# A fused two-layer decoder kernel: the context's high parts all on ScalarE, and the convolution's layer norm read from PSUM in four banks

## What was changed

In the attention of both layers GpSimd no longer casts. ScalarE makes all four high parts of the second half, right after the even head's exponentials at `t` = 4 (before, chunks 0 and 1, after the odd head's). GpSimd makes the four low parts before the odd head's low probabilities of `t` = 4, where before they stood behind them. In the convolution stage the transposes go to four banks, VectorE reads the statistics and the values from PSUM without the copy to `y`, and transposes back, values and the first queries are interleaved with the norm; the queries use two banks where they had four, and their first half starts when four blocks of x are split. All other edits follow from the counts of semaphores (`ln_y` is no longer raised by the convolution's eight norms).

```diff
             def half_lo(n, c, i):
 
-                if c >= 2 and i == 1:
-                    wait_apart(pool, A.half_own, 2 * n + c - 1)
-                else:
-                    wait_apart(pool, A.half_hi, 6 * n + 4 * i + c + 1)
+                wait_apart(pool, A.half_hi, 8 * n + 4 * i + c + 1)
                 src, hi, lo = half_part(c, i)
                 nc.gpsimd.tensor_tensor(lo, src, hi, ALU.subtract).then_inc(A.half_lo, 1)
-
-            def half_own(n, c):
-
-                wait_apart(pool, A.late_b, 16 * (n + 1))
-                src, hi, _ = half_part(c, 1)
-                nc.gpsimd.tensor_copy(hi, src).then_inc(A.half_own, 1)
...
                     for t in range(PAIRS):
                         if t == 4 and not last:
-                            half_own(b + (NB - 1) * L, 2)
-                            half_own(b + (NB - 1) * L, 3)
+                            for c in range(C):
+                                half_lo(b + (NB - 1) * L, c, 1)
                         odd_probs_lo(L, b, t)
...
-                        if t == 4 and not last:
-                            for c in range(C):
-                                half_lo(b + (NB - 1) * L, c, 1)
...
                         even_probs(b, t)
+                        if t == 4 and not last:
+                            for c in range(C):
+                                half_hi(L, b + 1, c, 1)
...
-                        if t in (2, 4) and not last:
-                            half_hi(L, b + 1, 0, t // 2 - 1)
-                            half_hi(L, b + 1, 1, t // 2 - 1)
+                        if t == 2 and not last:
+                            half_hi(L, b + 1, 0, 0)
+                            half_hi(L, b + 1, 1, 0)
...
-            for b in range(NB):
-                if b in (2, 4):
-                    values_hi(0, 0, 3 + b // 2)
-                act.wait_ge(ln_in, LN_CONV + b + 1)
-                wait(act, ln_x, LN_CONV + b - 1)
-                nc.scalar.activation(y[:, b % 2, :], ln_bank[b % 2][0:T, :], ACT.Copy).then_inc(ln_y, 1)
...
+            def conv_norm(b):
+                dve.wait_ge(ln_in, LN_CONV + b + 1)
+                norm_stats(LN_CONV + b, b % 2, conv_bank[b % 4][0:T, :])
+
+            def conv_apply(b):
+                norm_apply(LN_CONV + b, b % 2, conv_bank[b % 4][0:T, :], b)
+
+            conv_norm(0)
+            for b in range(1, NB):
+                conv_norm(b)
+                conv_apply(b - 1)
+                if b == 2:
+                    values_lo(0, 0, 4)
+                if b == 5:
+                    values_lo(0, 0, 5)
+                if b >= 3:
+                    transposed_lo(LN_CONV + b - 3, b - 3)
...
+            pe.wait_ge(conv_done, C * (NB + 1))
+            for b in range(4):
+                conv_transposed(b)
+            values(0, 0, 4)
+            transpose_x(LN_CONV, 0)
+            conv_transposed(4)
...
+            for u in range(2 * C):
+                if u % C == 0:
+                    pe.wait_ge(tx_lo, LN_CONV + NB // 2 * (1 + u // C))
+                query(0, wqo, u)
+                if u < 3:
+                    transpose_x(LN_CONV + 5 + u, 5 + u)
```

More of the change, by code:

```diff
@@ L233, in decoder_kernel @@
         bank4 = [t[:, i:i + KA] for i in (0, KA) for t in psS]
+        conv_bank = [psO[:, :], psJ[:, :], psT[:, 0:KA], psT[:, KA:2 * KA]]
         def tx_at(n):
-            return (bank4[2 + n % 2] if n // NB == LN_FFN0 // NB else bank4[n % 4])[:, 0:C * T]
+            if n // NB == LN_CONV // NB:
+                return bank4[n % 2 * 2][:, 0:C * T]
+            if n // NB == LN_FFN0 // NB:
+                return bank4[2 + n % 2][:, 0:C * T]
+            return bank4[n % 4][:, 0:C * T]
+        q_bank = [bank4[1], bank4[3]]
         nraw = psS[0][0:T, KEYS + 2 * T:KEYS + 2 * T + 2]
@@ L260, in sems @@
             return namedtuple("Sems", names)(*[sem(prefix + n) for n in names.split()])
-        A = sems("att_", "ctx_in0 ctx_in1 more_in late_a late_b ctx_hi ctx_even ctx_odd half_hi half_own half_lo k_mm k_hi k_lo kd_out0 kd_out1 ks_in0 ks_in1 ks_in2 ks_in3 v_mm v_hi v_lo "
+        A = sems("att_", "ctx_in0 ctx_in1 more_in late_a late_b ctx_hi ctx_even ctx_odd half_hi half_lo k_mm k_hi k_lo kd_out0 kd_out1 ks_in0 ks_in1 ks_in2 ks_in3 v_mm v_hi v_lo "
                          "q_mm q_hi q_lo q_out0 q_out1 qs_in0 qs_in1 qs_in2 qs_in3 s_mm maxed nm_hi nm t_mm rows_set st_mm exped pt_hi lo_even lo_odd pv_mm "
@@ L590, in shift, with add_bias @@
                   .then_inc(A.shift, 1)
[L592 to L596, removed]
+            def add_bias(L, b, n, done):
+                if not (isinstance(n, int) and n == NB):
+                    wait_apart(pool, ln_y, n - NB)
+                nc.gpsimd.tensor_tensor(resid[:, 0, :], x_res[:, b, :], rows[:, :], ALU.add).then_inc(done, 1)
             def split_ffn0(n):
@@ L614, in batch @@
                                 half_lo(b + (NB - 1) * L, c, 0)
-                        if t == 4 and not last:
-                            for c in range(C):
-                                half_lo(b + (NB - 1) * L, c, 1)
                         if t == 6:
-                            add_bias(L, b, None, base + b, A.resid_done)
+                            add_bias(L, b, base + b, A.resid_done)
                         if L == 0 and last and t - 1 in FFN0_AT:
@@ L778, in half_hi @@
                 else:
-                    act.wait_ge(A.late_a, 16 * (n + 1))
+                    act.wait_ge((A.late_a, A.late_b)[i], 16 * (n + 1))
                 if c == 0:
@@ L783, in half_hi, with query_hi @@
                 nc.scalar.activation(hi, src, ACT.Copy).then_inc(A.half_hi, 1)
[L785 to L796, removed]
+            def query_hi(L, u):
+                n = 2 * C * L + u
+                act.wait_ge(A.q_mm, n + 1)
+                if u >= 2:
+                    act.wait_ge((A.q_out0, A.q_out1)[u % 2], 16 * (n // 2))
+                dst, src = qst[:, u % 2, 0, :], q_bank[u % 2][:, 0:HALF]
+                if L == 0:
+                    nc.scalar.activation(dst, src, ACT.Identity, bias=col("bq", u % C)).then_inc(A.q_hi, 1)
+                else:
+                    nc.scalar.activation(dst, src, ACT.Copy).then_inc(A.q_hi, 1)
             def keys_hi(L, b, g, i):
@@ L937, in _ @@
                 values_hi(0, 0, j)
-            for b in range(NB):
-                if b in (2, 4):
-                    values_hi(0, 0, 3 + b // 2)
-                act.wait_ge(ln_in, LN_CONV + b + 1)
-                wait(act, ln_x, LN_CONV + b - 1)
-                nc.scalar.activation(y[:, b % 2, :], ln_bank[b % 2][0:T, :], ACT.Copy).then_inc(ln_y, 1)
-            for b in range(NB):
+            values_hi(0, 0, 4)
+            transposed_hi(LN_CONV, 0)
+            transposed_hi(LN_CONV + 1, 1)
+            values_hi(0, 0, 5)
+            for b in range(2, 5):
                 transposed_hi(LN_CONV + b, b)
             act.wait_ge(A.mask_out, 16)
-            queries_hi(0)
+            for u in range(2 * C):
+                query_hi(0, u)
+                if u < 3:
+                    transposed_hi(LN_CONV + 5 + u, 5 + u)
             for i in range(2):
@@ L1076, in _ @@
                 values_hi(1, 0, j)
-            queries_hi(1)
+            for u in range(2 * C):
+                query_hi(1, u)
             for i in range(2):
@@ L1185, in keys_lo, with query_lo @@
                     nc.vector.tensor_tensor(lo, psJ[:, 0:kn], hi, ALU.subtract).then_inc(A.k_lo, 1)
[L1187 to L1195, removed]
+            def query_lo(L, u):
+                dve.wait_ge(A.q_hi, 2 * C * L + u + 1)
+                hi, lo, src = qst[:, u % 2, 0, :], qst[:, u % 2, 1, :], q_bank[u % 2][:, 0:HALF]
+                if L == 0:
+                    nc.vector.scalar_tensor_tensor(lo, src, col("bq", u % C), hi, ALU.add, ALU.subtract)\
+                      .then_inc(A.q_lo, 1)
+                else:
+                    nc.vector.tensor_tensor(lo, src, hi, ALU.subtract).then_inc(A.q_lo, 1)
             def values_lo(L, b, j):
@@ L1262, in add_residual @@
                     nc.vector.tensor_tensor(y[:, 0, :], psO[0:T, 0:D], resid[:, 0, :], ALU.add).then_inc(ln_y, 1)
-                    dve.wait_ge(ln_y, base + b + 1)
+                    dve.wait_ge(ln_y, base - NB + b + 1)
                 def batch(b, last, first=False):
@@ L1390, in _ @@
             values_lo(0, 0, 3)
[L1391 to L1401, removed]
+            def conv_norm(b):
[13 more added lines that the diff above has]
+                    transposed_lo(LN_CONV + b - 3, b - 3)
+            conv_apply(NB - 1)
+            transposed_lo(LN_CONV + 5, 5)
+            for u in range(2 * C):
+                query_lo(0, u)
+                if u < 2:
+                    transposed_lo(LN_CONV + 6 + u, 6 + u)
             for i in range(2):
@@ L1413, in norm @@
                 nc.vector.tensor_tensor(y[:, s, :], src, other, ALU.add).then_inc(ln_y, 1)
-                dve.wait_ge(ln_y, n + 1)
```

(53 more changed lines are left out.)

## The program it belongs to

```python
# x (8, 100, 512), context (8, 722, 512), 16 heads of 32
x = layernorm(x + causal_conv(x) * x)                 # decaying taps over the 8 blocks
x = layernorm(x + cross_attention(x, context, Wq, Wk, Wv, Wo, biases))
x = layernorm(x + low_rank_ffn(x))
x = layernorm(x + retention(x))
x = layernorm(x + cross_attention(x, context, ..., pad_mask))
x = layernorm(x + gated_ternary_ffn(x))
```

## Baseline

| what | value |
|---|---|
| the profiled execution's own time | 2373.31 us |
| span of its profile | 2371.5 us |
| granted TensorE clock, mean of the span | 0.937 |
| TensorE busy | 2140.3 us, 90% |
| VectorE busy | 1048.1 us, 44% |
| ScalarE busy | 960.9 us, 41% |
| GpSimd busy | 803.0 us, 34% |

### One profiled run, no edit

The page is one execution under the profiler, slowest core; times in us unless marked ns, Lnnn a source line. Parts: engine busy times, 40 slices in busy tenths (PEclk is TensorE's granted clock), DMA queues, the critical chain, the costliest instruction groups (busy, mean ns, idle before and its releaser), DMA issues.

```text
span 2371.5 us, 36464 instructions
## 1 busy us (share of the span) xinstructions
PE 2140.3 (90%) x12528; PEld 1972.1 (83%) x12528; DVE 1048.1 (44%) x1707; ACT 960.9 (41%) x1667; POOL 803.0 (34%) x665
## 2 busy tenths in 40 slices
PE   5799999999878797789999999979999999999997
PEld 4788878888767676778788888869999999999987
DVE  7455656556555486346555556646500003000032
ACT  3355545455552354255554555532222223111141
POOL 0334333234445433343323333222222222222234
PEclk9899999999779787999999999979999999999999
DMA  4455445445311100464544554311111111111123
GB/s 162 126 151 143 129 130 152 116 131 141 116 57 32 47 0 18 138 174 123 152 132 116 143 150 122 106 47 60 62 63 59 56 61 62 62 61 54 62 73 98
DMA packets 131162, 230.57 MB, mean 97 GB/s; under 512 B 40024, under 2 KB 84312, under 8 KB 130968
## 3 DMA queue, kind: packets, MB, share of 16 engines
q1 hardware_dynamic: 131096, 229.71, 33.4%
HBM read 174.12 MB, written 55.53 MB: 97 GB/s over the span
## 4 chain that ended last, share of the span: by engine, by line
PE 55%; DVE 4%; POOL 3%; ACT 3%; issue 2%; DMA 1%; SPq 0%; POOLq 0%; DVEq 0%; ACTq 0%
PE psS L319 11%; PE psS L321 11%; PE psS L320 11%; PE psO L1736 3%; PE psJ L319 2%; PE psJ L320 2%; PE psJ L321 2%; PE psT L319 2%; PE psT L320 2%; PE psT L321 2%; PE psS L1695 1%; PE psT L1722 1%; POOL cT_lo L544 1%; PE psO L319 1%; PE psS L1722 1%
## 5 line engine op out<-in xcount | busy, mean ns | idle before, releaser
L741 POOL TENSOR_TENSOR fw_lo<-raw,fw_hi 128x1024 fp32r<-128x1024 f32 x96 | 236.5, 2464 | 550.3 <-ACT fw_hi L1019 550.3
L319 PE MATMUL psS<-hid_hi,fw_hi 128*128 128x400 f32 x1152 | 397.8, 345 | 3.5 <-DVE hid_lo L1622 3.0
L321 PE MATMUL psS<-hid_hi,fw_lo 128*128 128x400 f32 x1152 | 398.9, 346 | 0.0
L320 PE MATMUL psS<-hid_lo,fw_hi 128*128 128x400 f32 x1152 | 398.5, 346 | 0.0
L556 POOL TENSOR_TENSOR pT<-p,pT 128x600 fp32r<-128x600 f32 x128 | 188.7, 1474 | 608.5 <-ACT pT L837 607.2
L1213 DVE TENSOR_REDUCE psS<-psS 100x1 f32<-100x722 f32 x256 | 234.7, 917 | 228.3 <-PE psS L1695 227.9
L319 PE MATMUL psJ<-cT_hi,wk_hi 128*128 128x362 f32 (+1 forms) x512 | 191.5, 374 | 92.3 <-POOL cT_lo L544 53.5
L1622 DVE TENSOR_TENSOR hid_lo<-h_act,hid_hi 128x800 fp32r<-128x800 f32 x32 | 38.9, 1281 | 530.1 <-ACT hid_hi L1108 530.1
L319 PEld LDWEIGHTS psS<-hid_hi,fw_hi 128*128 128x128 f32 x1152 | 217.1, 188 | 7.1 <-DVE hid_lo L1622 4.7
L321 PEld LDWEIGHTS psS<-hid_hi,fw_lo 128*128 128x128 f32 x1152 | 218.4, 190 | 0.0
L320 PEld LDWEIGHTS psS<-hid_lo,fw_hi 128*128 128x128 f32 x1152 | 217.0, 188 | 0.0
(11 more groups left out here) (306 smaller groups left out, 4530.5 us busy)
## 6 DMA issues: line engine op xcount, KB each, us to landing
kS<-k_parts SPq DMA_DIRECT2D x384, 180.5 KB
raw<-ffn_dram SPq DMA_DIRECT2D x96, 512.0 KB, 3.4
k_parts<-kst SPq DMA_DIRECT2D x64, 362.0 KB, 3.3
k_parts<-kst SPq DMA_DIRECT2D x64, 360.0 KB, 2.9
ctx_raw<-ctxT_dram SPq DMA_DIRECT2D x32, 361.0 KB, 3.8
qS<-q_parts SPq DMA_DIRECT2D x192, 50.0 KB, 2.5
q_parts<-qst SPq DMA_DIRECT2D x16, 400.0 KB, 2.7
ctx_late<-ctxT_dram SPq DMA_DIRECT2D x14, 362.0 KB, 4.4
```

The source lines that it names most:

```text
L319: nc.tensor.matmul(out, st[0], mv_[0], start=first, stop=False)
L320: nc.tensor.matmul(out, st[0], mv_[1], start=False, stop=False)
L321: return nc.tensor.matmul(out, st[1], mv_[0], start=False, stop=last)
L741: nc.gpsimd.tensor_tensor(fw.lo[:, e, :], raw[:, e, :], fw.hi[:, e, :], ALU.subtract)\
```

## Forecast, written ahead of the run

TensorE was taken to bound the attention, busy 65.39 us of a 71.00 us batch. From 2371 us, less 52 (gap), 33 (clock) and 6 (convolution's stage), it forecast 2280 us, range 2262 to 2315.

## On the chip

New time over old: 0.961, so faster.

The changed kernel takes 2281.01 us (median of 4 runs, 2276.53 to 2287.18) beside 2374.13 us for the kernel before (4 runs, 2369.63 to 2378.52): a ratio of 0.961, 95% interval 0.9578 to 0.9641, 93 us less. The profiled execution took 2281.1 us, its span is 2279.3 us, and its granted clock is 0.956 where it was 0.937.

What follows compares the result with a forecast made beforehand.

Steps and rivals of the forecast that it cites:

- The gap and where it came from: Attention, 14 batches preparing a next context: TensorE's 3.7 us wait for GpSimd's low parts closes, saving 52 us.
- The clock: Attention, same 14 batches: without the gap the granted clock no longer falls from it, giving back 33 us, at most 39.
- The convolution's stage: Norm loses ScalarE's copy and overlaps the transposes; first query's product starts sooner, partly taken back: 6 us, an estimate.
- The way to the other side: Attention: ScalarE's four casts overrun their 2.34 us or wait for the late context transfer; gap and clock fall return, 2375 us.

## Afterwards

### Why the prediction was right

2280 us was forecast and 2281.01 measured. The mechanism stands, and the three terms, 52, 33 and 6 us, were of the right size: 50 to 55, 28 to 32 and 7 to 9 us by the runs. That the total came within 1 us is partly luck, since the forecast counted from 2371 us and 91 us down, where the kernel before has 2374.13 and 93 us were saved.

**The gap and where it came from.** It was said that TensorE bounds the attention and stands still for 3.7 us in each of 14 batches, since GpSimd idles for the odd head's probabilities before it makes the low parts that TensorE waits for. This is the main cause of the result: the attention's part of the change alone saved 86.0 us (2289.90 against 2375.91). The waits of TensorE for these low parts fell from 53.5 us to 3.3, so the 14 gaps were 50.2 us. The timing came out as forecast. The first two low parts were to start at 271.86 and end at about 273.7; this place lies 82.14 us earlier in the trace of after (the keys' product just ahead starts at 189.82 there and at 271.96 before), so at 189.72 and about 191.6. They started at 189.71 and ended at 191.62, ahead of the product at 193.11.

What closes the gap is the order of the work and not who casts. With every cast left on ScalarE and the low parts put back behind the odd head's, the kernel took 2371.44 us and the gap was 3.72 us again; with the low parts ahead and two casts given back to GpSimd it took 2282.43 us, the whole gain. The prediction named both in one breath ("GpSimd can start low parts where its casts stood") and gave the removal of GpSimd's casts a share that it doesn't have. Taking them off without moving the low parts only made GpSimd idle 3.86 us instead of 2.99 ahead of the same wait. The prediction put ScalarE's four casts into its idle 2.34 us, but did not say that the gain hangs on this: its casts of chunks 0 and 1 now come ahead of the odd head's exponentials. Before, they started at 275.48, when TensorE was already waiting, so that GpSimd's new order alone would have left an estimated 2.4 of the 3.72 us. No run tried it.

**The clock.** 33 us were counted for a granted clock that the gap brings down: 0.96 in a batch of 71 us, 2.8 us lost at most, 39 us in 14 batches, and less since smaller waits stay. The batch went from 70.57 to 64.57 us, 2.28 us more than the idle time, 32 us in 14 batches. That the idle time lowers the clock is shown by itself: with the gap filled by 20 unread matmuls and the low parts as late as before, the kernel took 27.8 us less (2348.12 against 2375.91), the product behind ran in 0.43 us instead of 0.64, and the five products after it in 0.33 us instead of 0.50. The reason given for 33 instead of 39 was wrong, though: the granted clock of a batch is 1.00 after, so the smaller waits cost no clock. A clock of 0.96 for 71 us is 5.7 us at the lower of the two levels, 1.2 GHz. The Trainium skill, "TensorE: Matmul & The Clock Gate", section "HAM oscillation — how this bites in real kernels", describes the same: a wait between bursts puts the next burst at the low clock, and the loss is half of the time spent there. That would be an estimated 2.8 us a batch; the traces have the fall of the clock, and a loss of 2.08 to 2.28 us.

**The convolution's stage.** 6 us were put down as an estimate, with part of an earlier start taken back. The first query's product starts 9.66 us sooner, 2.06 are given back before the next keys' product, and 7.6 arrive; by the runs, the whole change is 7 to 9 us faster than the attention's part alone. The term was low by 1 to 3 us. With the low parts put back, the same stage was worth only 4.5 us in the end: a lead of 6.3 us at the retention shrank on the way, 1.54 us of it in a stretch that ran at a granted clock of 0.96 instead of 1.00. So a few us of it depend on the clock later on.

**The way to the other side.** ScalarE's four casts were to overrun the 2.34 us in which it idled, or to wait for the late transfer. They take 1.67 us (188.78 to 190.45), wait for nothing, and leave 0.74 us of idle time. The condition did not come about.

The kernel with the filled gap and the changed one still differ by 3.92 us a batch (68.49 against 64.57), 55 us in 14. With the 27.8 us of the filled gap that is 83 of the 86.0 us of the attention's part; some 3 us stay unassigned.

### What to carry to other kernels

When the bounding engine waits for a helper, look at what the helper was waiting for just before: here it stood idle for a value of low urgency with the urgent work ready behind it in its queue, and putting that work back behind it cost 90 of the 93 us. Check also that what the urgent work reads is ready by then: here another engine's casts had to move forward as well. Price a periodic gap of TensorE with the slow products behind it, read from the granted clock of that stretch and from the durations of the products: here 3.7 us of gap cost 6.0. To tell the two apart, fill the gap with matmuls that nobody reads and leave the wait alone; if the time falls, the difference is the clock's.

### What the runs showed of the hardware that was not expected

Adding 280 matmuls of about 0.18 us each (3.52 us for 20), 49 us of work, made the kernel 27.8 us faster: they stood in idle time, and the granted clock of a batch was 1.00 with them and 0.96 without. The first gap of the kernel before was only 2.41 us, with 0.99 us of idle time shortly ahead of it, and the product behind took 0.64 us too.

VectorE's norm apply (100x512, subtract and multiply) took 0.52 us from the copy in SBUF and 0.78 us straight from PSUM, while its statistics took about 0.69 us from either. In before, and then in after:

```profile
55.62 0.68 DVE L1160 BATCH_NORM_STATS2 stats<-y 100x6 f32<-100x512 f32 x1
...
56.44 0.52 DVE L1167 TENSOR_SCALAR x_res<-y,mv,rstd 100x512 f32<-100x512 f32 x1
```

```profile
51.89 0.69 DVE L1160 BATCH_NORM_STATS2 stats<-psT 100x6 f32<-100x512 f32 x1
...
56.90 0.78 DVE L1167 TENSOR_SCALAR x_res<-psT,mv,rstd 100x512 f32<-100x512 f32 x1
```

The Trainium skill, "VectorE: DVE Perf Modes", section "The TRN2 errata — SBUF-src ops pay a fixed extra latency per instruction", gives at 0.96 GHz a fixed part of 58 cycles from SBUF and 120 from PSUM, and adds to either the elements divided by the factor of the perf mode. The fixed parts are an estimated 0.065 us apart, and the trace has 0.26 us. With a factor of 2 from SBUF and 1 from PSUM the same row would give an estimated 0.33 us; no run here shows which factor either form had.

Leaving out ScalarE's copy thus cost VectorE 8 times 0.26, some 2 us, in a stage that still came out ahead.
